# Two attention layers on eight cores: layer 1 fed by one turning matmul per block, with raw x as the key side of layer 0

## The diff under test

In layer 0 the key side becomes the raw x, rounded (twice) and its low part; the scale of the normalisation is applied to the query side g, and the shift drops out of the softmax or goes into g. h is made once in full precision, and G and V are full-precision matmuls on it. V gives, beside the values, 72 columns per token: h itself, and its share of layer 1's keys, queries and values. The statistics need one matmul for mean and variance instead of two; the inputs come in six loads, x in two halves.

T of layer 0 is no longer a transpose but a matmul with the "turn" weights. With the addition of V's columns on VectorE it gives, per token, layer 1's residual, keys, queries and values (gamma folded in). Three vector operations (L) split keys and queries into high and low parts, and Y turns those to channels. W, G, V and K of layer 1 are gone. Layer 1's query blocks 0 and 1 are done in two parts each: first key parts 0 to 2 with the maximum over these, later key part 3 with the maximum over all; VectorE joins them with the factor exp(old maximum - new maximum). So layer 1 has six jobs, each with its M and T. M turns a broadcast of the maxima to 128 rows. There are eight buffers for the exponentials instead of four, 30 dummies instead of 69, and new orders on all engines. The diff, cut to its core:

```diff
-X_LO = slice(C, 2 * C)
-G_LO = slice(2 * C, 3 * C)
+X_LO = slice(2 * C, 3 * C)
+G_LO = slice(C, 2 * C)
...
-NA, NB, NP, NO = 3, 3, 4, 2
+HALVES = N // HALF
+NA, NB, NP, NO = 3, 3, 8, 2
+KROWS = C + 1
+XROWS = STACK + 2
...
+SELF = 0, C
+KEYS = C, C + D1
+KQ = C, C + 2 * D1
+VALUE = C + 2 * D1, 2 * C + 2 * D1
+TOKEN = VALUE[1]
+TURN = TOKEN + 1
+VALUE_COLS = slice(VALUE[0], VALUE[0] + VW)
+VH = VW + TOKEN
+V_TILES = ((0, 1, 2), (3, 4, 5), (6, 7))
...
+JOBS = (
+    tuple((b, tuple(range(BLOCKS))) for b in range(BLOCKS)),
+    ((0, (0, 1, 2)), (1, (0, 1, 2)), (0, (3,)), (1, (3,)), (2, (0, 1, 2, 3)), (3, (0, 1, 2, 3))),
+)
...
 PE_ORDER = (
-    "Z14@0 N0@0 Z3@0 N1@0 W0@0 Z10@0 G0@0 Z1@0 V0@0 G1@0 Z3@0 S2@0 S1@0 Z1@0 V1@0 Z3@0 S0@0 S3@0 Z1@0 S4@0 "
-    "Z2@0 G2@0 Z4@0 M0@0 Z1@0 S5@0 S6@0 "
-    "X0@0 X1@0 S7@0 X2@0 G3@0 O0@0 S8@0 M1@0 X3@0 O2@0 S9@0 X4@0 O1@0 S10@0 X5@0 O3@0 S11@0 X6@0 X7@0 O4@0 S12@0 "
-    "O5@0 T0@0 M2@0 S14@0 O6@0 S13@0 X8@0 X9@0 O7@0 Y0@0 S15@0 X11@0 O8@0 T1@0 X10@0 O9@0 M3@0 "
-    "W0@1 O10@0 X12@0 X13@0 O11@0 Y1@0 G0@1 X14@0 X15@0 T2@0 O12@0 O13@0 S0@1 G1@1 O14@0 V0@1 Y2@0 O15@0 "
-    "S4@1 T3@0 Z2@0 S1@1 Z5@0 Y3@0 Z1@0 S2@1 Z4@0 G2@1 Z1@0 K0@1 Z4@0 S3@1 V1@1 S5@1 G3@1 Z3@0 M0@1 Z6@0 S6@1 "
-    "X0@1 S7@1 X1@1 X2@1 S8@1 O0@1 M1@1 X3@1 O2@1 O1@1 S9@1 X4@1 X5@1 S10@1 O3@1 S11@1 X6@1 X7@1 O4@1 S12@1 O5@1 "
-    "M2@1 S13@1 O6@1 T0@1 S14@1 X8@1 O7@1 S15@1 X10@1 X9@1 X11@1 T1@1 O8@1 M3@1 O9@1 X12@1 X13@1 O10@1 O11@1 "
-    "X14@1 X15@1 O12@1 T2@1 O13@1 O14@1 O15@1 T3@1 "
+    "Z9@0 E0@0 Z6@0 N0@0 W0@0 Z9@0 G0@0 G3@0 G1@0 V1@0 S3@0 S0@0 V0@0 S1@0 S2@0 G2@0 V2@0 S7@0 M0@0 S6@0 S5@0 X0@0 "
+    "S4@0 X1@0 X2@0 S12@0 O0@0 O1@0 M1@0 S8@0 X3@0 S9@0 S10@0 X4@0 X5@0 S11@0 X6@0 S13@0 O2@0 O3@0 S15@0 M2@0 T0@0 "
+    "S14@0 X7@0 X8@0 X9@0 O4@0 O5@0 O6@0 O7@0 O8@0 O9@0 X10@0 X11@0 Y0@0 M3@0 T1@0 O10@0 O11@0 X12@0 X13@0 T2@0 S0@1 "
+    "Y1@0 O12@0 O13@0 Y2@0 X14@0 S1@1 X15@0 S2@1 S5@1 O14@0 O15@0 M0@1 S6@1 S4@1 T3@0 X0@1 X1@1 S10@1 X2@1 S9@1 M1@1 "
+    "O0@1 O1@1 O2@1 Y3@0 S8@1 X4@1 X5@1 S3@1 S11@1 X6@1 S7@1 O4@1 O5@1 O6@1 M2@1 S12@1 M3@1 M4@1 S15@1 X3@1 X7@1 "
+    "S13@1 X8@1 S14@1 T0@1 X9@1 O3@1 O7@1 M5@1 T1@1 T2@1 X10@1 X11@1 X12@1 O8@1 O9@1 O10@1 O11@1 X13@1 X14@1 T4@1 "
+    "X15@1 T3@1 O12@1 O13@1 O14@1 O15@1 Z3@0 T5@1 "
 ).split()
-RING_A = [s for s in PE_ORDER if s[0] in "WGSTY"]
-RING_B = [s for s in PE_ORDER if s[0] in "VMXK"]
+RING_A = [s for s in PE_ORDER if s[0] in "GSTY"]
+RING_B = [s for s in PE_ORDER if s[0] in "VMX"]
 O_ORDER = [s for s in PE_ORDER if s[0] == "O"]
+        w_all = sb("w_all", [KROWS, XROWS + VH])
+        h = sb("h", [KROWS, N])
+        x_st = sb("x_st", [XROWS, N], F32R)
+        g_st = sb("g_st", [XROWS, N], F32R)
...
+        tokens = sb("tokens", [P, KT, VALUE[0] + VW])
+        kq = sb("kq", [P, KT, P], F32R)
+        k_st = sb("k_st", [P, N], F32R)
+        q_st = sb("q_st", [P, N], F32R)
...
+                    nc.scalar.copy(w_all[:, 0:XROWS + VW], nat_ps[0:KROWS, 0:XROWS + VW])._wait_ge(
+                        nat_full, 1).then_inc(w_kept, 1)
...
+                    nc.scalar.copy(x_st[0:COPIES, half(i)], x_rep[:, half(i)])._wait_ge(
+                        x_loaded[i], 16).then_inc(hi_done, 1)
...
+                    nc.scalar.activation(g_st[:, block_cols(i)], bank_a("G" + s[1:])[0:XROWS, 0:BLOCK], ACT.Copy,
+                                         scale=gn_scale[0:XROWS, :])._wait_ge(
+                        a_full, in_a("G" + s[1:]) + 1).then_inc(hi_done, 1)
...
+                    nc.scalar.copy(k_st[0:GROUP, block_cols(i)], bank_a(f"Y{i}@0")[0:GROUP, 0:BLOCK])._wait_ge(
+                        a_full, in_a(f"Y{i}@0") + 1).then_inc(k_made, 1)
...
+                    nc.scalar.activation(fall_exp[:, block_tiles(b)], fall[:, block_tiles(b)], ACT.Exp,
+                                         scale=SCALE[1])._wait_ge(
+                        fall_made, D_ORDER.index(f"D{i}@1") + 1).then_inc(fall_turned, 1)
...
+                    row = (g_st, q_st)[l][ONE:ONE + 1, block_cols(JOBS[l][i][0])]
+                    nc.scalar.mul(row, bank_b(s)[0:1, 0:BLOCK], -1.0)._wait_ge(
+                        b_full, in_b(s) + 1).then_inc(b_free, 1)
...
+                elif kind == "G":
...
+                    gate(nc.tensor.matmul(bank[0:XROWS, 0:BLOCK], w_nat, h[:, block_cols(i)], start=True, stop=True),
+                         a_free, free_a(s)).then_inc(a_full, 1)
...
+                        last = nc.tensor.matmul(bank[:, place_in_bank * VH:(place_in_bank + 1) * VH], h[:, tile(t)], w_vh,
+                                                start=True, stop=True)
...
+                        made = in_a(f"G{b}@0") + 1
+                        queries, keys = g_st, x_st
...
+                        wait_once(k_made, K_ORDER.index(f"K{k}@1") + 1)
+                        made = in_a(f"Y{b}@0") + 1
+                        queries, keys = q_st[0:ONE, :], k_st[0:ONE, :]
...
+                        last = nc.tensor.transpose(bank[:, tile(t)],
+                                                   mx[l][:, i, t:t + 1].bitcast(F32).to_broadcast([P, P]), ident[:, :])
+                        gate(last, max_ready, MAXIMA.index(f"F{i}@{l}") + 1)
...
+                        values = vh[:, kt, 0:VW] if l == 0 else tokens[:, kt, VALUE_COLS]
...
+                        turn = nc.tensor.matmul(bank[:, 0:2 * TURN], o_sb[g % NO][:, :], w_c("turn"), start=True,
+                                                stop=True)
...
+                        last = nc.tensor.transpose(bank[:, tile(t)], kq[:, i * BLOCK_TILES + t, :].bitcast(F32),
+                                                   ident[:, :])
+                        gate(last, kq_split, 2 * L_ORDER.index(f"L{i}@0") + 2)
...
+            nc.vector.tensor_scalar(group_var[:, :], gn_ps[:, 0:1], gn_ps[:, 1:2], gn_ps[:, 2:3], ALU.mult,
+                                    ALU.add)._wait_ge(gn_mean, 1).then_inc(var_done, 1)
...
+                    nc.vector.tensor_scalar(h[0:C, block_cols(i)], x_rep[0:C, block_cols(i)], gn_scale[0:C, 0:1],
+                                            gn_shift[0:C, 0:1], ALU.mult, ALU.add)._wait_ge(
+                        x_loaded[i * BLOCK // HALF], 16).then_inc(h_made["dve"], 1)
...
+                    nc.vector.scalar_tensor_tensor(out=lo, in0=bank_a(s)[G_LO, 0:BLOCK], scalar=gn_scale[G_LO, 0:1],
+                                                   in1=lo.bitcast(F32), op0=ALU.mult, op1=ALU.subtract)._wait_ge(
+                        hi_done, HI_ORDER.index("g" + s[1:]) + 1).then_inc(a_free, 1)
...
+                    b, keys = JOBS[l][i]
+                    found = max(in_a(f"S{b * BLOCK_SLOTS + k}@{l}") for k in range(keys[-1] + 1)) + 1
+                    nc.vector.reduce_max(mx[l][:, i, :], mx_part[l][:, block_tiles(b), 0:keys[-1] + 1], AX)._wait_ge(
+                        a_free, found).then_inc(max_ready, 1)
...
+                    nc.vector.tensor_tensor(fall[:, block_tiles(JOBS[1][i][0])], mx[1][:, before, :].bitcast(F32),
+                                            mx[1][:, i, :].bitcast(F32), ALU.subtract)._wait_ge(
+                        max_ready, max(MAXIMA.index(f"F{j}@1") for j in (before, i)) + 1).then_inc(fall_made, 1)
...
+                    nc.vector.tensor_copy(places(0, GROUP), pairs)._wait_ge(
+                        a_free, in_a("T" + s[1:]) + 1).then_inc(kq_high, 1)
+                    nc.vector.tensor_copy(places(2 * D1, GROUP + D1), pairs).then_inc(kq_split, 1)
+                    nc.vector.tensor_tensor(places(D1, GROUP + 2 * D1), pairs, places(0, GROUP).bitcast(F32),
                                             ALU.subtract)._wait_ge(
...
+                    nc.vector.tensor_copy(q_st[0:GROUP, block_cols(i)], bank_a(s)[GROUP:2 * GROUP, 0:BLOCK])._wait_ge(
                         a_full, in_a(s) + 1).then_inc(a_free, 1)
...
                         last = nc.vector.scalar_tensor_tensor(
-                            out=out_sb[:, i * BLOCK_TILES + t, :], in0=turned[:, t, 0:C], scalar=recs[:, t:t + 1],
-                            in1=x_tok[:, i * BLOCK_TILES + t, :], op0=ALU.mult, op1=ALU.add)
-                        if t == 0:
-                            last._wait_ge(rec_done, l * BLOCKS + i + 1)
+                            out=tokens[:, kt, 0:TOKEN], in0=turned[:, t, 0:TOKEN], scalar=recs[:, t:t + 1],
...
+                            join = nc.vector.scalar_tensor_tensor(
+                                out=both_parts[:, kt, :], in0=first_part[:, kt, :], scalar=fall_exp[:, kt:kt + 1],
+                                in1=turned[:, t, 0:C + 1], op0=ALU.mult, op1=ALU.add)
...
+                    nc.gpsimd.tensor_tensor(x_st[X_LO, block_cols(i)], x_rep[0:C, block_cols(i)],
+                                            x_st[0:C, block_cols(i)].bitcast(F32), ALU.subtract)._wait_ge(
+                        hi_done, HI_ORDER.index(f"h{i * BLOCK // HALF}@0") + 1).then_inc(lo_made["pool"], 1)
```

(214 more changed lines are left out.)

444 lines of the change are left out of this document (226 added, 218 removed), and 11 rows, old and new, of tables (ACT_ORDER, DVE_ORDER).

## What the kernel has to compute

```python
# layer 0: x is one image, N = 1024 tokens of C = 32 channels
h = group_norm(x, gamma, beta)          # 8 groups, eps 1e-3
q, k, v = h @ wq + bq, h @ wk + bk, h @ wv + bv
a = softmax(q @ k.T * 32 ** -0.5)       # 1024 x 1024
x1 = h + (a @ v) @ wp + bp
# layer 1: queries and keys have 4 channels only
q, k, v = x1 @ Wf + bf, x1 @ Wg + bg, x1 @ Wh + bh
out = gamma1 * (softmax(q @ k.T) @ v) + x1
```

## Baseline

| what | value |
|---|---|
| time, median of 3 runs | 69.11 us (68.95 to 69.26) |
| the profiled execution's own time | 69.5 us |
| its span (slowest core; all cores 65.3 to 68.0) | 68.0 us |
| TensorE matmuls busy | 63.0 us (93%), 529 instructions |
| VectorE busy | 37.9 us (56%), 92 instructions |
| ScalarE busy | 31.8 us (47%), 72 instructions |
| GpSimd busy | 5.6 us (8%) |
| DMA moved | 0.99 MB |
| the chain that ended last | PE 88%, DMA 5%, DVE 2% |

### Profiler output for the unedited kernel

How to read it: one execution, slowest core, us unless ns; L and a number is a source line. 1 busy time by engine, 2 the same in 40 slices (tenths; PEclk the granted TensorE clock), 3 DMA queues, 4 the chain that set the end, 5 groups by cost and what they waited for, 6 DMA issues and landing times.

```text
span 68.0 us, 1388 instructions; the slowest of 8 cores (65.3 to 68.0 us)
## 1 busy us (share of the span) xinstructions
PE 63.0 (93%) x529; PEld 48.5 (71%) x529; DVE 37.9 (56%) x92; ACT 31.8 (47%) x72; POOL 5.6 (8%) x12
## 2 busy tenths in 40 slices
PE   0989999999999999999999999999999999999920
PEld 0636778898887786876688776889788778677800
DVE  1032286748797565757146949987907667700330
ACT  0700194300578364288479240544856725967210
POOL 4700396000000000000000000000000000000000
PEclk9999999999999999999999999999999999999999
DMA  0893000000000000000000000000000000110011
GB/s 0 188 167 101 0 0 0 0 0 0 14 0 0 0 0 0 0 0 10 0 0 5 0 0 0 0 10 0 0 0 0 0 0 2 27 19 0 0 19 19
DMA packets 1538, 0.99 MB, mean 15 GB/s; under 512 B 1147, under 2 KB 1403, under 8 KB 1532
## 3 DMA queue, kind: packets, MB, share of 16 engines
q1 hardware_dynamic: 1276, 0.38, 3.4%
q10 hardware_dynamic: 256, 0.53, 3.2%
HBM read 0.78 MB, written 0.13 MB: 13 GB/s over the span
## 4 chain that ended last, share of the span: by engine, by line
PE 88%; DMA 5%; DVE 2%; issue 1%; ACT 0%; DVEq 0%
PE o_ps L418 27%; PE ring_a L378 17%; PE o_ps L335 13%; PE ring_b L401 12%; DMA x_quarters<-x_quarters_in 5%; PE ring_b L368 3%; PE ring_b L392 3%; PE ring_a L442 3%; PE ring_a L359 2%; PE ring_a L447 2%; PE o_ps L341 2%; PE ring_a L346 2%; PE ring_a L353 1%; PE ring_b L431 1%; DVE bn_parts L468 1%
## 5 line engine op out<-in xcount | busy, mean ns | idle before, releaser
L520 DVE TENSOR_REDUCE mx_part<-ring_a 128x2 f32<-128x512 f32 x32 | 21.6, 688 | 8.4 <-PE ring_a L378 8.3
L301 ACT ACTIVATE probs<-ring_b 128x512 f32<-128x512 f32 x32 | 17.7, 597 | 7.2 <-PE ring_b L401 7.2
L418 PE MATMUL o_ps<-probs,val 128*64 128x128 f32 x256 | 19.9, 283 | 0.0
L335 PE MATMUL o_ps<-zeros 128*128 128x256 bf16 x69 | 15.1, 356 | 1.6 <-DVE zeros L465 1.6
L418 PEld LDWEIGHTS o_ps<-probs,val 128*64 128x64 f32 x256 | 13.4, 136 | 3.8 <-issue 0.5
L378 PE MATMUL ring_a<-x_st,g_st 128*128 128x256 f32 x64 | 15.8, 341 | 0.0
L378 PEld LDWEIGHTS ring_a<-x_st,g_st 128*128 128x128 f32 x64 | 10.6, 212 | 2.7 <-issue 1.6
L401 PE MATMUL ring_b<-g_st,x_st 128*128 128x256 f32 x64 | 11.5, 291 | 0.0
L335 PEld LDWEIGHTS o_ps<-zeros 128*128 128x128 bf16 x69 | 7.7, 127 | 4.2 <-issue 1.6
L401 PEld LDWEIGHTS ring_b<-g_st,x_st 128*128 128x128 f32 x64 | 9.0, 190 | 0.7 <-ACT g_st L293 0.2
L273 ACT CAST g_st<-ring_a 128x256 fp32r<-128x256 f32 x8 | 3.0, 374 | 6.4 <-PE ring_a L359 6.3
(11 more groups left out here) (43 smaller groups left out, 35.2 us busy)
## 6 DMA issues: line engine op xcount, KB each, us to landing
x_rep<-x_rep_in ACTq DMA_DIRECT2D x1, 384.0 KB, 5.5
pack_a<-pack_a_in ACTq DMA_DIRECT2D x1, 129.5 KB, 3.3
x_quarters<-x_quarters_in SPq DMA_DIRECT2D x1, 128.0 KB, 3.1
out<-out_sb SPq DMA_DIRECT2D x4, 32.0 KB, 1.6
pack_b<-pack_b_in SPq DMA_DIRECT2D x1, 115.6 KB
```

The lines of the kernel that those rows point to most:

```text
L301: nc.scalar.activation(probs[j % NP][:, :], bank_b(s)[:, :], ACT.Exp, scale=SCALE[l])._wait_ge(b_full, in_b(s) + 1).then_inc(b_free, 1)
L335: nc.tensor.matmul(o_ps[0][:, BLOCK:BANK], zeros[:, 0:P], zeros[:, :], start=True, stop=True)
L418: last = nc.tensor.matmul(o_ps[g % NO][q * VW:(q + 1) * VW, 0:BLOCK // 2], val[l][:, kt, :], probs[O_ORDER.index(s) % NP][:, q0:q0 + BLOCK ...
L520: nc.vector.reduce_max(mx_part[l][:, tiles, k:k + 1], bank[:, :].rearrange("p (t k) -> p t k", k=BLOCK), AX)._wait_ge(a_full, in_a(s) + 1) ...
```

## Forecast, written ahead of the run

TensorE was taken to bound the kernel almost everywhere, nearly nine tenths of the span. 69.1 us less 3 in the prologue and 5 between the layers gives 61.1; it predicted 61.3 us, range 59.0 to 64.5.

## Timing with the edit

Faster: a run takes 7.4% less time than it did.

The changed kernel took 64.01 us (median of 4 runs, 63.37 to 64.46), against 69.03 us for the kernel before (4 runs, 68.19 to 69.26): a ratio of 0.926, 95% interval 0.903 to 0.950. The changed kernel has 27 dummies (9, 6, 9 and 3 in its order list, and 27 on its page), where the description of the change says 30.

A forecast was written before the change was run, and what follows sets the result against it.

The forecast's parts named there:

- The border: From T3 of layer 0 to X0 of layer 1, 6.75 us before: a net gain of about 5 us.
- 4.9 us that could go: Between the layers: of 6.75 us only five S, Y3 and M0, about 1.8 us, are needed; the rest can go.
- 1.9 us of removed work: Ahead of T3 of layer 0: W, G and V work that goes too, a gain of 1.9 us.
- 1.0 us for two more maxima and turns: Layer 1's two more M and T on TensorE: a cost of 1.0 us set against the gain between the layers.
- 1 us for new waits: Between the layers: 1 us left for new waits for the vector work from T2 to M0.
- a start of layer 0's X about 3 us earlier: Prologue: one statistics matmul fewer, key side not waiting for statistics, 24 dummies instead of 43; about 3 us gained.
- about 5 us at the half pace: Prologue: G and V become longer full-precision matmuls, about 5 us of TensorE work, counted against the gain.
- the way to the other side: Fewer dummies and short gaps hold TensorE at half pace through much of layer 0 and the border: about 71 us; slower 0.04.

## Review

### Why the time fell by 5 us and not by 8

**Main cause.** The wait between the two layers went. In the kernel before, 6.75 us passed from the turn of layer 0's last block to the first exponential scores of layer 1, on all eight cores; after the change it is 0.27 us. With the new turning matmul, but with layer 1's first two blocks done in one part each, 5.05 us remained on every core (that kernel took 71.48 us; the rest of its layer 1, in another order of steps, was longer too). So the shorter relay (no joined weights, no query, value or turn step of layer 1 in it) brought about 1.7 us, and the two-part softmax, which lets layer 1 start without layer 0's last block, 4.8 us. With layer 0's query and value matmuls padded so that the clock scatters less between cores, undoing the two parts, with the step order of the kernel before in layer 1, moved the time from 57.24 to 62.56 us. The other half of the story is a loss: the start of layer 0 came 2.4 us later.

**The border: right in its direction, too cautious in size.** The forecast counted 4.9 us that could go and 1.9 us of removed work, set 1.0 us for two more maxima and turns and 1 us for new waits against them, and came to 5 us. It did not say how much the shorter relay and how much the two parts would bring. Measured: 6.5 us at the border, 0.9 us in layer 0 and 0.8 us in layer 1, 8.2 us in all. The new waits did not come: the chain runs through TensorE without a break from 39.84 to 42.03 us. The forecast left five score steps, the turning of layer 0's last block to channels (Y3, 0.39 us before) and the first row of maxima of layer 1 (M0) in the border; in the changed order Y3 comes after layer 1 has started and M0 before the last turn of layer 0. The two more jobs did not lengthen layer 1 either. The rows suggest why: a run of 8 value matmuls takes 0.59 us, of 16 1.02, of 32 1.90, so each run has some 0.16 us once (an estimate), and layer 1 has 5 runs after, 12 before. No run tests this alone; with one part each and again 12 runs layer 1 took 17.7 us, the padded kernel with two parts 16.75. The 26 dummies there did not set the wait: without them the kernel before took 70.92 us against 69.17, with the way from layer 0's first exponential scores to layer 1's 28.2 us on four cores and 28.8 on the others, against 28.4. They also kept TensorE at the full pace there.

**The step that failed is the prologue: "a start of layer 0's X about 3 us earlier".** The first exponential scores of layer 0 came 2.4 us later, at 21.00 us. Two things were wrong in this step.

First, the price of the new full-precision query and value matmuls. The forecast gave them about 5 us at the half pace (1.2 GHz instead of 2.4). On the slowest core they held 7.8 us, 5.7 more than the same steps before, while the earlier first query matmul and the dummies taken out gave back only 1.6 and 3.2 us. The scores and the turned maxima ahead of that point took 1.5 us more.

Second, the pace. It rose near 25 us and not before 18.2 us as in the kernel before. What stands between 18.2 and 21.0 us would take half as long at the full pace, some 1.4 us less (an estimate from the chain): so with the pace of the kernel before, layer 0's first exponential scores would still have started near 19.6 us, 1 us later and not 3 earlier. The clock then cost more behind that point, up to 25 us.

What held the pace down is shown by one change. With these matmuls on 33 of the array's 128 rows, four score matmuls took 0.85 us up to 21 us and 0.48 only after 25. With zeros filled in to 128 rows and nothing else of substance changed they took 0.48 at 12.23 us, the first exponential scores started at 14.4 to 16.4 us on all cores, the query and value matmuls held 5.2 us, and the kernel took 57.24 us instead of 64.01 (ratios to the kernel before 0.828 and 0.926). The slowest core is then 2.2 us ahead of the kernel before at the start of layer 0 and gains another 2.7 us up to the last turn of layer 0. The forecast had named a long half pace as the way to the other side, and blamed fewer dummies for it; that is not what lifts the pace: with 16 more dummies among these matmuls the half pace lasted to 24.7 us or later on seven of eight cores, on the slowest beyond 30, and the kernel took 67.49 us. Why 33 rows and 128 differ stays open.

The Trainium skill, "TensorE: Matmul & The Clock Gate", section "What's actually happening", says that the throttled clock is the default and activity releases it. The traces agree: every core begins with dummies at 0.23 us each, where later ones take 0.11. The same page's section "HAM oscillation — how this bites in real kernels" says that waits can bring the throttle back. The trace of the kernel before without border dummies agrees: TensorE busy 1.03 of 2 us from 40 us on, then a granted clock of 0.50 from 44 to 50 us.

**The sum.** By spans, +2.4 - 0.9 - 6.5 - 0.8 = -5.8 us (68.0 to 62.1 us, the tenth left is rounding); by medians -5.0 us. The forecast's own sum gives 61.1 us; it said 61.3 us with 59.0 to 64.5. The measured 64.01 lies inside, near its end, by luck: a loss of 2.4 us in place of a gain of 3 met a gain of 8.2 us in place of 5. Two errors of 5.4 and 3.2 us on opposite sides made the total look better than its steps.

### What to carry to other kernels

When a matmul's contraction (the rows of the array that it fills) shrinks, ask what the clock will do. At a given pace six value matmuls took the same time on 33 rows and on 128 (0.69 and 0.70 us), but the zero rows brought the full pace earlier and were worth 6.8 us, more than the whole change had brought. Where the next stage's first result needs the last block of the stage before, splitting that first result (a running maximum, here for two blocks) can be worth more than shortening the relay: 4.8 against 1.7 us. Price a prologue at both paces, count its new matmuls row by row (7.8 us here, not 5), and look at all cores: two of eight showed the faster start in the first profile.

### What was not expected of the hardware

- The granted clock in the records was 1.00 on six cores while their matmuls ran at the half pace up to 25 us (four score matmuls 0.85 us at 20.15, 0.48 at 26.05). The cores whose record shows a lower mean, 0.935, were the fast ones: 57.0 and 57.2 us against 61.4 to 62.1. The Trainium skill, "TensorE: Matmul & The Clock Gate", section "Seeing it yourself", warns that the clock events in traces can be unreliable, and this trace agrees.
- 33 rows or 128 changed when the pace rose: near 25 us, or between 8.9 and 12.2 us on the core shown, for the same columns. Whether the query or the value matmuls weigh more was not tried.
- Sixteen dummies among the 33-row matmuls did not lift the half pace, but cores at the full pace kept it with them: seven such cores took 55.8 to 56.4 us with a mean clock of 0.999 or 1.000. Without these dummies seven took 57.0 to 57.3 us with 0.933 to 0.936, and the two of them in the trace fell back at 11.5 to 13 us, with TensorE busy without a gap; why they did is not shown.
- Score matmuls take 0.24 us for two after others of their kind and 0.43 for two right after value products, so the order of steps has a price of its own.
